# First layer's gate computed from the un-normed tokens, with the norm's scale and mean applied to the logits

**Profiler page.** One profiled execution on the slowest core, in us unless ns is written; L12 is line 12 of the kernel. 1 busy time (PEld: TensorE's weight loads), 2 busy tenths in 40 slices (PEclk: granted clock), 3 DMA queues, 4 the chain that ended last, 5 costly groups with the idle time before them and its releaser, 6 DMA issues.

```text
span 1050.8 us, 22103 instructions
## 1 busy us (share of the span) xinstructions
PE 922.0 (88%) x8068; PEld 466.2 (44%) x8069; DVE 794.1 (76%) x1617; ACT 619.0 (59%) x943; POOL 434.6 (41%) x681
## 2 busy tenths in 40 slices
PE   4559999999999999687946799999999999997993
PEld 2112222222222223666944355555555555554983
DVE  5589999999999962434653288899898998996255
ACT  6217777777777786361214566666666666655743
POOL 3041220001000013033530259997878787785332
PEclk9659999999999999666986899999999999997997
DMA  3454622122020003201236101110100000000113
GB/s 105 124 101 71 132 51 69 30 41 68 3 69 1 2 2 113 48 21 45 63 95 192 33 28 37 35 32 27 28 21 27 28 26 23 27 17 16 44 46 99
DMA packets 72299, 53.56 MB, mean 51 GB/s; under 512 B 9844, under 2 KB 66132, under 8 KB 72197
## 3 DMA queue, kind: packets, MB, share of 16 engines
q1 hardware_dynamic: 69125, 46.73, 17.9%
q0 software_dynamic: 3072, 5.48, 1.6%
HBM read 38.21 MB, written 13.69 MB: 49 GB/s over the span
## 4 chain that ended last, share of the span: by engine, by line
PE 71%; DVE 10%; POOL 7%; issue 4%; ACT 3%; DMA 1%; SPq 1%; DVEq 0%; ACTq 0%; POOLq 0%
PE ps L1151 12%; PE ps L1135 10%; PE ps L1102 9%; PE ps L1416 8%; PE ps L1379 8%; PE ps L1280 4%; PE ps L1290 4%; PE ps L1392 3%; PE ps L1367 3%; DVE mx_halves L1572 2%; POOL m_tokens_sorted L580 2%; PE ps L1400 2%; PE ps L1350 2%; POOL arena L731 1%; SPq L360 1%
## 5 line engine op out<-in xcount | busy, mean ns | idle before, releaser
L1572 DVE TENSOR_REDUCE mx_halves<-ps 128x1 f32<-128x512 f32 x512 | 329.8, 686 | 31.8 <-PE ps L1102 26.6
L882 ACT ACTIVATE arena<-ps 128x1024 f32<-128x1024 f32 x256 | 248.1, 1021 | 107.8 <-PE ps L1135 107.6
L1760 DVE TENSOR_REDUCE key_max<-ps 128x64 f32<-128x1024 f32 x128 | 156.6, 1224 | 37.7 <-PE ps L1379 32.3
L1379 PE MATMUL ps<-arena 64*128 64x256 f32 x1024 | 134.0, 381 | 5.6 <-ACT arena L987 4.6
L995 ACT ACTIVATE arena<-ps 128x1024 f32<-128x1024 f32 x128 | 131.1, 1024 | 12.3 <-PE ps L1400 10.5
L1151 PE MATMUL ps<-arena 128*32 128x512 f32 x1024 | 137.2, 608 | 0.6 <-ACT arena L882 0.6
L1135 PE MATMUL ps<-arena 123*128 123x512 bf16 x512 | 135.7, 386 | 0.3
L1102 PE MATMUL ps<-arena 48*128 48x512 bf16 x512 | 105.2, 408 | 29.5 <-DVE mx_halves L1572 19.4
L1004 ACT ACTIVATE xnT_and_red<-ps 128x256 f32<-128x256 f32 x128 | 49.2, 384 | 130.5 <-DVE xnT_and_red L1789 130.5
L636 POOL CAST max_parts<-neg_max 128x16 bf16<-128x16 f32 x16 | 3.1, 193 | 262.8 <-DVE neg_max L1561 249.2
L1102 PEld LDWEIGHTS ps<-arena 48*128 48x128 bf16 x512 | 24.8, 93 | 186.2 <-DVE mx_halves L1572 168.3
(11 more groups left out here) (275 smaller groups left out, 1311.5 us busy)
## 6 DMA issues: line engine op xcount, KB each, us to landing
arena<-v_padded SPq DMA_DIRECT2D x128, 64.0 KB
arena<-q_parts SPq DMA_DIRECT2D x240, 32.0 KB
arena<-in_L_ffn_w SPq DMA_DIRECT2D x2, 2048.0 KB, 8.8
arena<-in_L_ffn_w SPq DMA_DIRECT2D x16, 256.0 KB, 6.6
m_tokens_sorted<-xnT_and_red SPq DMA_DIRECT2D x2, 1548.0 KB, 15.0
arena<-m_tokens_sorted SPq DMA_DIRECT2D x48, 64.5 KB
arena<-k_parts SPq DMA_DIRECT2D x48, 64.0 KB
arena<-k_parts SPq DMA_DIRECT2D x24, 96.0 KB
```

Source lines behind the costliest of these rows:

```text
L882: act.activation(probs[:, k % 2, 2 * pair:2 * pair + 2, :], ps[:, 2 * pair:2 * pair + 2, :], ACT.Exp, scale=SCALE) \
L1379: mm = pe.matmul(ps[:, 2 * (n % SRING) + x, g2 * TB * W:(g2 + 1) * TB * W], kdiag[side, c % 2, i, g2 * HG * WIN:(g2 + 1) * HG * WIN], qk[s ...
L1572: dve.tensor_reduce(mxh[:, X % 2, i % 2, i // 2:i // 2 + 1], ps[:, MX + r % MXN, :], AX, ALU.max, negate=True).then_inc(sem("ring_taken"), 1)
L1760: dve.tensor_reduce(cmax[:, n % 2].rearrange("p (g s) -> p g s", s=TB), ps[:, t:t + 2, :].rearrange("p a (g s j) -> p (a g) s j", s=TB, j= ...
```

**Old kernel.**

| what | value |
|---|---|
| median of 3 runs | 1051.17 us (1047.16 to 1052.28) |
| the profiled execution | 1052.59 us, its span 1050.8 us |
| TensorE matmul busy | 922.0 us, 88% |
| VectorE busy | 794.1 us, 76% |
| ScalarE busy | 619.0 us, 59% |
| GpSimd busy | 434.6 us, 41% |
| granted TensorE clock, 413 to 427 us | 1.00 |
| the same, 427 to 431 us | 0.89 |
| the same, 431 to 446 us | 0.50 |
| the same, 446 to 453 us | 0.67 |
| the same, 453 to 462 us | 0.93 |
| the same, 462 to 484 us | 0.50 |
| the same, 484 to 540 us | 0.93 |

**Task.**

```python
x = x + _msa(_layernorm(x, ln1_w, ln1_b), w_qkv, w_proj)
x = x + _moe_mlp(_layernorm(x, ln2_w, ln2_b), gate_w, gate_b, w1, w2)

def _layernorm(x, w, b):
    m = jnp.mean(x, axis=-1, keepdims=True)
    v = jnp.mean(jnp.square(x - m), axis=-1, keepdims=True)
    return (x - m) * jax.lax.rsqrt(v + EPS) * w + b

def _moe_mlp(x, gate_w, gate_b, w1, w2):          # E = 8 experts, one for each token
    logits = xf @ gate_w + gate_b
    one_hot = jax.nn.one_hot(jnp.argmax(logits, axis=-1), E)
    h = gelu(jnp.einsum('td,edh->teh', xf, w1))
    out = jnp.einsum('te,ted->td', one_hot, jnp.einsum('teh,ehd->ted', h, w2))

# splat attention on the first norm's tokens x, S = 64 positions p
d2 = jnp.maximum(x2 + p2 - 2.0 * (x @ p.T), 0.0)
gauss = splat_amplitudes * jnp.exp(-0.5 * d2 / (scales * scales))
```

**Modification.** The norm of a token is (x - mean) * r * w + b, so its logits are r * (x @ (w * gate_w)) - mean * r * (sums of w * gate_w) + (sums of b * gate_w) + gate_b. The new code makes `gate_wb` (w * gate_w and b * gate_w) and its sums over the width by one matmul with ones, ahead of the transposes of the attention's results. The tokens before their norm (`moe_tok`) are transposed chunk by chunk as soon as each chunk is added, copied from PSUM by ScalarE and multiplied with `gate_wb`. VectorE then applies scale and mean to the 16x8 logits in four operations, picks the expert, and only then applies the norm to its half of the tiles, ahead of the slots. The transposes and the evacuation of the normed tokens are gone; the scatter waits for ScalarE's half of the norm. A square root on one number stands on ScalarE ahead of its copies. On TensorE the counts stand ahead of the distances. Semaphores of the two layers' weights and scatters are merged.

```diff
@@ -94,6 +94,7 @@
 ARENA = 28672
 MOE0 = E * EWB
 SC, MX, MXN, YB = 0, 4, 3, 7
+MSA_BANK = (4, 5, 7, 1)
 AHEAD = 5
 BIG = -1.0e30
 BLOCKS = B * NB
@@ -200,6 +201,8 @@
         sqd[name] = sb("w_" + name, [D, D])
     wqkv = sb("wqkv", [D, 3 * D])
     gate_w = sb("gate_w_sb", [D, E])
+    gate_wb = sb("gate_w_by_norm", [D, 2 * E])
+    gate_sums = sb("gate_sums", [P, 2 * E])
     wproj = sb("wproj", [D, D])
     splatT = sb("splatT", [D, S])
     splat = sb("splat", [S, D])
@@ -333,7 +336,7 @@
             n = turn * XR + u
             if isinstance(n, int) and n == FIRST_TILE[self.tag]:
                 self.eng.wait_ge(sem("experts_ready"), RUN[self.tag])
-                self.eng.wait_ge(sem(f"{self.tag}_weights"), 16 * (1 + E + (self.tag == "m1")))
+                self.eng.wait_ge(sem("expert_weights"), 16 * (1 + E + (self.tag == "m1") * (2 + E)))
             width = EWB if self.tag == "m1" else EW
             e = self.eng.value_load(tile_expert[0:1, bass.ds(n, 1)], min_val=0, max_val=E - 1)
             self.copy(wcur[:, u % ER, 0:width], wall[:, bass.ds(e, 1), 0:width].rearrange("p o w -> p (o w)")) \
@@ -574,12 +577,14 @@
         def scatter_ready(tag):
             pool.wait_ge(sem("slots_cleared"), 2 * 16)
             pool.wait_ge(sem("slots_ready"), RUN[tag])
+            if tag == "m0":
+                pool.wait_ge(sem("ln_by_act"), NCH // 2)
 
         def scatter(tag, src, t):
 
             pool.indirect_dma_start(
                 out=xs_d[tag][:, :], out_offset=bass.IndirectOffsetOnAxis(ap=tok_slot[tag][:, t:t + 1], axis=0),
-                in_=src[:, t, :], in_offset=None).then_inc(sem(f"{tag}_scattered"), 16)
+                in_=src[:, t, :], in_offset=None).then_inc(sem("scattered"), 16)
 
         def send_results(tag):
 
@@ -891,9 +896,11 @@
             act.activation(hT[:, c * CH:(c + 1) * CH], ps[:, 4 + c, :], ACT.Copy).then_inc(sem("yT_ready"), 1)
 
 
-        act.wait_ge(sem("w_in"), 6 * 16)
+        act.activation(warm[:], eps[:], ACT.Sqrt)
+        for c in range(NCH):
+            act.wait_ge(sem("msaT_in_psum"), c + 1)
+            act.activation(hT[:, c * CH:(c + 1) * CH], ps[:, MSA_BANK[c], :], ACT.Copy).then_inc(sem("msaT_ready"), 1)
         norm(1, tmp_tok, moe_tok)
-        evacuate(hT, "h2T_in_psum", "h2T_ready", "L0_ffn_ln2")
 
 
         for c in range(NCH):
@@ -1172,6 +1179,9 @@
         pe.wait_ge(sem("y_taken"), GROUPS * QH)
         pe.wait_ge(sem("scores_taken"), GROUPS * STEPS * 2)
         pe.wait_ge(sem("w_in"), 6 * 16)
+        pe.wait_ge(sem("gate_sums_ready"), 1)
+        pe.wait_ge(sem("ring_taken"), turn_place(HALVES - 1) + 1)
+        pe.matmul(ps[:, 4, 0:2 * E], ones[:], gate_wb[:], start=True, stop=True).then_inc(sem("gate_sums_in_psum"), 1)
         for t in range(NT):
             if t >= 4:
                 pe.wait_ge(sem("quotients"), t - 3)
@@ -1181,6 +1191,8 @@
         for t in range(NT):
             if t % 4 == 0:
                 pe.wait_ge(sem("quotients"), t + 4)
+            if t == 0:
+                pe.wait_ge(sem("gate_sums_ready"), 2)
             m = pe.transpose(ps[:, 4 + t // 4, (t % 4) * P:(t % 4 + 1) * P], tmp_tok[:, t, :], ident[:])
             if t % 4 == 3:
                 m.then_inc(sem("yT_in_psum"), 1)
@@ -1191,14 +1203,30 @@
                           start=True, stop=True)
             if t % 4 == 3:
                 m.then_inc(sem("proj_in_psum"), 1)
-        pe.wait_ge(sem("msa_done"), 1)
-
-
-        transpose_all(tmp_tok, 1, "h2_ready", "h2T_in_psum")
-        pe.wait_ge(sem("h2T_ready"), NCH)
-        for t in range(NT):
-            m = pe.matmul(ps[:, 6, t * E:(t + 1) * E], hT[:, t * P:(t + 1) * P], gate_w[:], start=True, stop=True)
-        m.then_inc(sem("gate_in_psum"), 1)
+        def turn_msa(c):
+
+            pe.wait_ge(sem("msa_done"), c + 1)
+            for t in range(4 * c, 4 * c + 4):
+                m = pe.transpose(ps[:, MSA_BANK[c], (t % 4) * P:(t % 4 + 1) * P], moe_tok[:, t, :], ident[:])
+            m.then_inc(sem("msaT_in_psum"), 1)
+
+        def gate(c):
+
+            pe.wait_ge(sem("msaT_ready"), c + 1)
+            for t in range(4 * c, 4 * c + 4):
+                m = pe.matmul(ps[:, 6, t * E:(t + 1) * E], hT[:, t * P:(t + 1) * P], gate_wb[:, 0:E],
+                              start=True, stop=True)
+            if c == NCH - 1:
+                m.then_inc(sem("gate_in_psum"), 1)
+
+        turn_msa(0)
+        turn_msa(1)
+        gate(0)
+        turn_msa(2)
+        gate(1)
+        turn_msa(3)
+        gate(2)
+        gate(3)
 
         def route_counts(tag, bank):
 
@@ -1220,6 +1248,7 @@
             if t % 4 == 3:
                 m.then_inc(sem("xnT_in_psum"), 1)
 
+        route_counts("m0", 7)
         pe.wait_ge(sem("splat_scale2"), 1)
         for c in range(NCH):
             cs = slice(c * CH, (c + 1) * CH)
@@ -1227,7 +1256,6 @@
             pe.matmul(ps[0:S, c, :], splatT[:], xnT[:, cs], start=True, stop=False)
             pe.matmul(ps[0:S, c, :], ones[:, 0:S], xsqT[:, cs], start=False, stop=True) \
                 .then_inc(sem("d2_in_psum"), 1)
-        route_counts("m0", 7)
 
         for t in range(NT):
             if t % 4 == 0:
@@ -1475,11 +1503,15 @@
             dve.scalar_tensor_tensor(col[:, 3, :], col[:, 1, :], D / 4.0, col[:, 2, :], ALU.mult, ALU.add) \
                 .then_inc(sem("ln_var"), 1)
 
-        def ln_apply(dst, src, n, done):
+        def ln_scales(n):
 
             dve.wait_ge(sem("ln_std"), B + n)
             chain(dve.reciprocal(col[:, 3, :], col[:, 4, :]), st)
             dve.tensor_tensor(col[:, 1, :], col[:, 0, :], col[:, 3, :], ALU.mult).then_inc(sem("ln_scale"), 1)
+            dve.wait_ge(sem("ln_scale"), B + n)
+
+        def ln_apply(dst, src, n, done):
+
             for t in range(NT // 2):
                 last = dve.tensor_scalar(dst[:, t, :], src[:, t, :], col[:, 0, t:t + 1], col[:, 3, t:t + 1],
                                          ALU.add, ALU.mult)
@@ -1491,6 +1523,7 @@
         def layernorm(dst, src, n, done, chunk=None):
 
             ln_stats(src, chunk)
+            ln_scales(n)
             ln_apply(dst, src, n, done)
 
         dve.memset(Ks[HALF:HALF + MXK, 0].bitcast(F32), 0.0).then_inc(sem("ksrows_zero"), 1)
@@ -1597,6 +1630,15 @@
         dve.wait_ge(sem("splat_scale2"), 1)
 
 
+        dve.wait_ge(sem("w_in"), 6 * 16)
+        dve.wait_ge(sem("rows_in"), 3 * 16)
+        dve.tensor_scalar(gate_wb[:, 0:E], gate_w[:], lncol["L0_ffn_ln2_w"][:], None, ALU.mult)
+        dve.tensor_scalar(gate_wb[:, E:2 * E], gate_w[:], lncol["L0_ffn_ln2_b"][:], None, ALU.mult) \
+            .then_inc(sem("gate_sums_ready"), 1)
+        dve.wait_ge(sem("gate_sums_in_psum"), 1)
+        dve.tensor_copy(gate_sums[:, 0:E], ps[:, 4, 0:E])
+        dve.tensor_tensor(gate_sums[:, E:2 * E], ps[:, 4, E:2 * E], gate_b[:], ALU.add).then_inc(sem("gate_sums_ready"), 1)
+        dve.wait_ge(sem("gate_sums_ready"), 2)
         for t in range(NT):
             dve.wait_ge(sem("y_tok_in_psum"), t + 1)
             v = ps[:, t % 4, :].rearrange("p (h r) -> p h r", r=32)
@@ -1609,11 +1651,10 @@
             last = dve.tensor_tensor(moe_tok[:, 4 * c:4 * c + 4, :],
                                      ps[:, c, :].rearrange("p (t d) -> p t d", d=D),
                                      xn_tok[:, 4 * c:4 * c + 4, :], ALU.add)
-        last.then_inc(sem("msa_done"), 1)
-        dve.wait_ge(sem("msa_done"), 1)
-
-
-        layernorm(tmp_tok, moe_tok, 1, "h2_ready")
+            last.then_inc(sem("msa_done"), 1)
+        dve.wait_ge(sem("msa_done"), NCH)
+        ln_stats(moe_tok)
+        ln_scales(1)
 
         def ebc(v):
             return v.unsqueeze(2).broadcast_to([P, NT, E])
@@ -1658,11 +1699,16 @@
             dve.tensor_scalar(tile_expert[:, n0:n0 + MTILES], te_f[:], float(E - 1), None, ALU.min) \
                 .then_inc(sem("experts_ready"), 1)
 
-        dve.wait_ge(sem("rows_in"), 3 * 16)
+        def by_expert(v):
+            return v.unsqueeze(1).broadcast_to([P, NT, E])
+
         dve.wait_ge(sem("gate_in_psum"), 1)
-        chain(dve.tensor_tensor(route[:, 0], ps[:, 6, 0:NT * E].rearrange("p (t e) -> p t e", e=E),
-                                gate_b[:].unsqueeze(1).broadcast_to([P, NT, E]), ALU.add), st)
+        dve.tensor_tensor(route[:, 0], ps[:, 6, 0:NT * E].rearrange("p (t e) -> p t e", e=E), ebc(col[:, 3, :]), ALU.mult)
+        chain(dve.tensor_tensor(route[:, 1], ebc(col[:, 1, :]), by_expert(gate_sums[:, 0:E]), ALU.mult), st)
+        chain(dve.tensor_tensor(route[:, 1], route[:, 1], by_expert(gate_sums[:, E:2 * E]), ALU.add), st)
+        chain(dve.tensor_tensor(route[:, 0], route[:, 0], route[:, 1], ALU.add), st)
         first_max(route[:, 0], chosen[:], "m0")
+        ln_apply(tmp_tok, moe_tok, 1, "h2_ready")
         route_slots("m0", 7)
 
         dve.wait_ge(sem("gaussT_ready"), NCH)
@@ -1808,7 +1854,7 @@
             if n >= QLAG + CHUNK and (n - QLAG) % CHUNK == 0:
                 quotients((n - QLAG) // CHUNK - 1)
```

(11 more changed lines are left out.)

**Outcome.** New time over old: 0.9854, so faster.

The new kernel takes 1035.21 us (median of 4 runs, 1032.9 to 1038.39) against 1051.72 us before (4 runs, 1047.16 to 1052.38). The ratio is 0.9854 with a 95% interval of 0.9813 to 0.9896, so it is 1.0 to 1.9% faster.

What follows compares the result with a forecast made beforehand. After the first layer's attention one relay, not an engine, bounds the kernel (426.9 to 485.3 us). The first tile moves by 485.3 - 470 = about 15 us, so 1051 - 15 = 1036 us, between 1030 and 1042.

Steps and rivals of the forecast that it cites:

- Where the gate would end: After the first layer's attention, transposes and gate run under the statistics at 0.11 us a pass and end near 432 us.
- The table load off the path: On ScalarE, the table load goes ahead of scale and mean, which are ready near 432 us.
- Not all of the earlier slots is gained: Before the first expert tile: slots 19.5 us earlier, but the splat result, near 470 us, lets the tile move about 15.
- ScalarE's first copy of that branch: Start of the splat chain, at 447.1 us before: moves 11.6 us, as ScalarE ends its norm half near 435.5.
- The work added ahead of the first quotient: Behind the first layer's attention, the change adds about 0.5 us ahead of the first quotient.
- nothing behind it changes but its start: From the first expert tile on, only the start moves, by about 15 us.
- the clock during TensorE's wait for the choice of the expert: If TensorE falls to half clock in this wait, the distances cost twice their time; about 3 us of the gain go.
- The other side: First-layer tiles: TensorE at half clock in half of their 50 us adds about 25 us, near 1061 us; slower 0.02.

**Why the prediction was right.**

**The main cause.** The change took 16.05 us out of the stretch between the first layer's attention and its first expert tile (72.13 to 56.08 us), and the medians differ by 16.5 us. The larger part of it comes from running the gate's transposes, copies and passes under the second norm's statistics. With the change in place but TensorE made to wait until the statistics ended, the stretch was 65.4 us and the kernel 1046.63 us: 9.3 of the 16 us went with this overlap and the clock that it keeps. The other 6.7 us are the rest of the change together: the evacuation and the norm no longer ahead of the gate, the table load moved, the counts placed first. Of these only the last was undone by itself: with the token counts put back behind the distances, and the overlap kept, the stretch was 60.2 us, 4.1 us longer (one run). The 9.3 and the 4.1 were not undone together, and both act on when the splat branch's distances start, so they need not add up.

**Where the gate would end.** The prediction had it about 18.8 us into the stretch (432 us in the time of the old trace), at 0.11 us a pass. It ended at 18.9 us, and its last 16 passes took 1.91 us. The clock was 1.00 there, where it had been 0.50. The clock at the gate by itself was the smaller part: the old kernel, with TensorE kept busy by unused matmuls up to the gate, ran the gate in 3.84 us instead of 7.00 and shortened the stretch by 3.7 us only (whole kernel: ratio 0.9981, 0.9961 to 1.0).

**The table load off the path.** The prediction moved ScalarE's table load ahead of the statistics' end. The wait for the square root was 1.28 us of load and 0.32 us of work behind the statistics; it is 0.32 us now. The Trainium skill, page "ScalarE: Activation LUTs", section "What ACT_TABLE_LOAD costs", gives about 1283 ns for the load and about 1380 ns more for a drain. The trace agrees on the load (1.28 us) and shows no such drain on this path: from VectorE's last statistic at 431.02 us to the start of the square root at 432.38 it was 1.36 us in all, on an engine that had been idle for 7.88 us. Nor does the load for the splat branch's exponentials show one, on a busy ScalarE: in the new kernel it starts 0.02 us behind the operation before it, and the next starts 0.01 us behind the load.

**Not all of the earlier slots is gained.** This is the step that set the number. The slots are the places to which the tokens are scattered for their experts; the first expert tile waits for the scattered tokens and for the result of the splat branch. The prediction moved each of the two by its own amount and took the later one. The slots came 20.1 us earlier (47.8 to 27.7 us into the stretch; predicted 19.5), but the splat result only 13.1 us earlier (69.1 to 56.0; predicted 12.2 and perhaps one more). ScalarE's first copy of that branch moved by 11.9 us (predicted 11.6), and the distances follow it after 1.2 us where it had been 2.5. Before, the splat result was 3.0 us ahead of the tile, and the scattered tokens bound it; now the splat result binds it and the tokens have room. That was tested from both sides. With 28 of the splat branch's 32 summing passes left out, the splat result came 5.1 us earlier, but the tile moved by 4.0 us only and stopped at the scattered tokens. With the token counts put back behind the distances the slots came 8.1 us later and the tile 4.1 us.

**What was off.** Two terms, both small. The work added ahead of the first quotient was put at 0.5 us and is 0.2 (the quotient starts 0.98 us into the stretch instead of 0.76). And "nothing behind it changes but its start" was not quite so: from the first expert tile to the first addition behind the last one (at 521.4 us; before at 538.7) it took 54.45 us instead of 53.45. Neither moves the sum by more than 1 us. That the forecast of 1036 us lies 0.8 us from the median is in part luck: the stretch gained 1 us more than forecast, and the four executions spread over 5.5 us. On the clock during TensorE's wait for the choice of the expert the prediction counted on 1.00 and put a price of 3 us on a fall; it was 1.00 from 424 to 444 us. The fall does happen in an edited kernel: with the counts behind the distances TensorE idled for 2.5 us ahead of them, the granted clock was 0.52 from 434 to 436 us, and the first four distance passes took 3.58 us instead of 1.72.

**The other side.** The prediction's strongest way to a slower kernel, half clock in half of the first-layer tiles, did not come: the granted clock was 1.00 from 476 to 521 us, as it had been from 492 to 539 us before. Only the start was a little slower: behind the first tile it stayed at 0.50 until 474 us, 7.1 us on, and before it had begun to rise between 490 and 492 us, 4.7 to 6.7 us on.

**What to carry to other kernels.**

Where a linear product stands behind a norm, its scale and mean can be applied to the small result, and the product can then run under the norm's statistics; here more than half of the gain hangs on the overlap (9.3 of 16 us were lost when the product was held back), so it has to be placed there. Before summing such a gain, list every chain that meets at the next join and shift each by its own amount: here one moved by 20.1 us, the other by 13.1, and the join by 16.05 since it changed its binder. A later change to this stretch should first shorten the splat branch, and finds 4.0 us there before the scatter binds.

**What the runs showed of the hardware.**

TensorE's granted clock did not follow its idle time alone. It fell from 1.00 to 0.50 after idle time (from the projection's end at 426.2 us in the old kernel, to 0.55 in the slice from 430 to 431 us), as expected. But it also fell while TensorE was busy all the time: in the old kernel with unused matmuls up to the gate it was 0.57 from 442 to 446 us with TensorE busy for 4.00 of 4.00 us, and what it had just done were the gate's 32 passes of 8 columns in 3.84 us, at 1.00. In the new kernel with the token counts moved behind the distances and unused matmuls put in their old place, it fell to 0.51 at 431 us, right after the 32 gate passes too, though the very same sequence up to there ran at 1.00 in the new kernel itself. The Trainium skill, page "TensorE: Matmul & The Clock Gate", Part 1, calls the number of slow matmuls at a kernel's start variable from run to run; here a fall in the middle of the kernel varied too. The same page ties half clock to an idle engine and full clock to a busy one, which by the trace's busy time the measurement contradicts here; what let the clock fall was not tested. For the reader of a profile: a matmul group's time at full clock is no promise for the next execution. Here such a fall cost the 16 transposes behind it 1.2 and 1.5 us (3.18 and 3.50 us instead of the 1.95 of the new kernel).
